# Four blocks of instructions joined into one, and the filler matmuls between the tiles of the first attention left out

**Profile.** The page is one execution under the profiler, slowest core; times in us unless marked ns, Lnnn a source line. Parts: engine busy times, 40 slices in busy tenths (PEclk is TensorE's granted clock), DMA queues, the critical chain, the costliest instruction groups (busy, mean ns, idle before and its releaser), DMA issues. The chain is left out here.

```text
span 268.6 us, 4918 instructions; the slowest of 8 cores (263.0 to 268.6 us)
## 1 busy us (share of the span) xinstructions
PE 216.9 (81%) x1440; PEld 111.9 (42%) x1440; DVE 164.2 (61%) x321; ACT 138.4 (52%) x305; POOL 138.9 (52%) x155
## 2 busy tenths in 40 slices
PE   7838778798897798998855999589869968699982
PEld 2312244333434246745312434235224434379871
DVE  0305868898888852743903619247697931369994
ACT  0535759989979622076005230041045775389880
POOL 1170669999999429600998219880440000048550
PEclk9986779999999689999977757799997999979999
DMA  5796621010101898500002200002100000000000
GB/s 128 207 218 131 182 93 41 1 39 0 43 1 42 235 210 214 174 20 1 4 1 78 78 2 0 0 2 68 59 0 4 2 1 2 0 0 2 1 4 20
DMA packets 17977, 15.52 MB, mean 58 GB/s; under 512 B 3008, under 2 KB 14784, under 8 KB 17952
## 3 DMA queue, kind: packets, MB, share of 16 engines
q1 hardware_dynamic: 17664, 14.70, 21.4%
q0 software_dynamic: 144, 0.39, 0.6%
q10 hardware_dynamic: 144, 0.13, 0.1%
HBM read 11.35 MB, written 0.13 MB: 43 GB/s over the span
## 5 line engine op out<-in xcount | busy, mean ns | idle before, releaser
L588 DVE TENSOR_REDUCE neg_max<-PS 128x2 f32<-128x1024 f32 x32 | 37.7, 1211 | 9.7 <-PE PS L348 9.7
L1402 POOL TENSOR_TENSOR turned<-exp_ring 128x512 f32<-128x512 f32 x14 | 16.9, 1215 | 45.3 <-ACT exp_ring L1365 44.0
L281 POOL TENSOR_TENSOR exp_ring<-exp_ring 128x512 f32<-128x512 f32 x21 | 28.2, 1345 | 3.1
L781 PE MATMUL PS<-warm 128*128 128x512 f16 x85 | 28.1, 457 | 0.3 <-PEq L172 0.3
L348 PE MATMUL PS<-k_stack,q_stack 96*128 96x512 f16 x64 | 20.2, 407 | 9.6 <-ACT exp_ring L515 5.2
L360 PE MATMUL PS<-ident,exp_ring 128*128 128x128 f32 x128 | 21.4, 293 | 6.3 <-POOL exp_ring L281 3.9
L514 ACT ACTIVATE exp_ring<-PS,neg_max 128x512 f32<-128x512 f32 x32 | 22.3, 698 | 7.8 <-DVE neg_max L588 7.7
L360 PEld LDWEIGHTS PS<-ident,exp_ring 128*128 128x128 f32 x128 | 15.2, 148 | 20.3 <-issue 18.9
L218 ACT ACTIVATE turned<-PS 128x512 f32<-128x512 f32 x27 | 16.4, 608 | 12.1 <-PE PS L360 12.0
L153 POOL TENSOR_TENSOR expert_halves<-w_stage,expert_halves 128x512 f16<-128x512 f32 x18 | 21.6, 1198 | 1.9
L515 ACT ACTIVATE exp_ring<-PS,neg_max 128x512 f32<-128x512 f32 x32 | 22.4, 700 | 0.0
(11 more groups left out here) (240 smaller groups left out, 480.4 us busy)
## 6 DMA issues: line engine op xcount, KB each, us to landing
w_stage<-in_fcT SPq DMA_DIRECT2D x8, 256.0 KB, 3.2
k_stack<-in_piwT SPq DMA_DIRECT2D x1, 2048.0 KB, 10.3
w_stage<-in_prT SPq DMA_DIRECT2D x8, 256.0 KB, 2.8
k_stack<-qk_parts SPq DMA_DIRECT2D x7, 128.0 KB, 2.7
q_stack<-o_squared SPq DMA_DIRECT2D x6, 128.0 KB, 2.3
k_stack<-o_squared SPq DMA_DIRECT2D x6, 128.0 KB, 2.3
q_stack<-qk_parts SPq DMA_DIRECT2D x5, 128.0 KB, 5.4
w_stage<-in_patT SPq DMA_DIRECT2D x2, 256.0 KB, 6.9
```

The costliest lines, as they stand in the source:

```text
L281: nc.gpsimd.tensor_tensor(a, a, c, ALU.add).then_inc(joined[1], 1)
L588: nc.vector.tensor_reduce(M.nm0[:, n % 4, :], PS[:, bank:bank + 2, :], AX.X, ALU.max, negate=True).then_inc(maxed, 1)
L781: pe.matmul(PS[:, bank, :], M.warm[:, 0:P], M.warm[:], start=True, stop=True)
L1402: nc.gpsimd.tensor_tensor(M.sq1[u % A.SB], M.r[u % A.RB], M.r[u % A.RB], ALU.mult).then_inc(sq_done, 1)
```

**Starting point.**

| what | value |
|---|---|
| time, median of 2 executions | 275.68 us (270.95 and 280.41) |
| time of the profiled execution | 270.34 us |
| span of its slowest core (core 5) | 268.6 us |
| PE, DVE, ACT, POOL busy | 81%, 61%, 52%, 52% of the span |
| mean granted TensorE clock of the core | 0.902 |
| filler matmuls of the first stage (L379) | 65, 19.7 us busy |
| filler matmuls of the second and third stage (L781, L1091) | 85 and 42 |
| ScalarE table loads | 12, of 1.28 us each |

**Computes.**

```python
# differential attention (layer 0), x is (4, 512, 128)
dots = jnp.einsum('bhqd,bhkd->bhqk', q, k)
attn_w = jax.nn.softmax(dots.astype(jnp.float32), axis=-1)
attn_w = attn_w.reshape(B, H, 2, T, T)
attn_w = attn_w[:, :, 0] - lam * attn_w[:, :, 1]
attn = jnp.einsum('bhqk,bhkd->bhqd', attn_w, v)
rms = jnp.sqrt(jnp.mean(attn * attn, axis=-1, keepdims=True))
attn = gamma * (attn / (rms + EPS)) * (1.0 - LAMBDA_INIT)
...
# the whole
x = _layernorm(x + _L0_attn_ref(x, ...))
x = _layernorm(x + _L0_ffn_ref(x, ...))   # gelu, top-k, softmax, gelu, top-k
x = _layernorm(x + _L1_attn_ref(x, ...))
x = _layernorm(x + _L1_ffn_ref(x, ...))   # top-2 of 8 experts, relu squared
```

**Modification.** The stage functions return one function for each engine, and a single Block at the end calls the four of each engine one after the other. The meetings of all engines between stages are gone. In their place are waits on single semaphores where one stage reads what the one before wrote. `M.fill["tile"]` goes from 2 to 0, and the first stage cuts 10 chunks of weights in place of 11 (the second stage then cuts 5). The diff, with its lines of mere indentation left out and cut to its core:

```diff
-    ctx = ExitStack()
     def sem(name):
-        return ctx.enter_context(nc.semaphore(f"l0_{name}"))
+        return M.ctx.enter_context(nc.semaphore(f"l0_{name}"))
...
-        block = ctx.enter_context(nc.Block())
...
-        @block.scalar
-        def _(act):
+    def scalar(act):
...
             act.wait_ge(rows, NTI // 2)
-            nc.scalar.activation(M.Rb[:, 0:BANK], PS[:, 4, :], ACT.Copy)
+        nc.scalar.activation(M.Rb[:, 0:BANK], PS[:, 4, :], ACT.Copy).then_inc(M.rows_out, 1)
             act.wait_ge(rows, NTI)
-            nc.scalar.activation(M.Rb[:, BANK:2 * BANK], PS[:, 5, :], ACT.Copy)
+        nc.scalar.activation(M.Rb[:, BANK:2 * BANK], PS[:, 5, :], ACT.Copy).then_inc(M.rows_out, 1)
...
+    return Engines(sync, gpsimd, tensor, scalar, vector)
# second stage: gpsimd before ties(0), vector before compare(0)
+        pool.wait_ge(M.rows_out, 2)
...
+        dve.wait_ge(M.rows_out, 2)
# third stage: gpsimd, tensor
+        pool.wait_ge(M.picked, 3)
...
+        pool.wait_ge(M.rstd_out, 1)
...
+        pe.wait_ge(M.turns, 4)
             warm(0, M.fill["l1_start"])
             pe.wait_ge(M.stack1_in, 16 * 5)
             pe.wait_ge(M.low1_in, 16)
+        pe.wait_ge(M.v_added, 1)
# fourth stage: tensor
             for t in range(NQ):
+            pe.wait_ge(M.x3, t + 1)
                 mm = pe.transpose(PS[:, 7, t * P:(t + 1) * P], M.x[:, t, :], M.ident[:])
             mm.then_inc(xT, 1)
             pe.wait_ge(x_hi, 1)
+        pe.wait_ge(M.cut, NCHUNK)
             hidden(0)
# build
-        M.cuts = (3 * 11, 3 * 15, 3 * 19)
+        M.cuts = (3 * 10, 3 * 15, 3 * 19)
...
-        M.fill = dict(start=8, tile=2, norm=16, x1=4, process=4, agg=4, norm2=11, xnT=4, compare=2, acts3=2, l0_end=5, ffn_end=20,
+        M.fill = dict(start=8, tile=0, norm=16, x1=4, process=4, agg=4, norm2=11, xnT=4, compare=2, acts3=2, l0_end=5, ffn_end=20,
...
+        block = ctx.enter_context(nc.Block())
...
+        @block.tensor
+        def _(pe):
+            att0.tensor(pe)
+            ffn0.tensor(pe)
+            att1.tensor(pe)
+            ffn1.tensor(pe)
# the other four engines in the same way
```

More of the change, by code:

```diff
@@ new lines, in layer0_attention, with stack, head_columns, turned_tile @@
+    var, std, x1 = sem("var"), sem("std"), sem("x1")
+    x1T, x_hi, x_lo = sem("x1T"), sem("x_hi"), sem("x_lo")
+    acts, gelu, diag, rows = sem("acts"), sem("gelu"), sem("diag"), sem("rows")
+    def stack(a, g, i):
+        return a[0:SROWS, 4 * g + i, :]
+    first = 2 * A.EARLY
+    def head_columns(bank):
+        return PS[:, bank, 0:NT * H0].rearrange("p (q h) -> p q h", h=H0)
+    def turned_tile(n):
+        g, j, qt = A.tile(n)
+        return M.turned[:, g % 2, j, :, qt * P:(qt + 1) * P]
@@ new lines, in take, with parts @@
+    def take(eng, n):
+        eng.wait_ge(turned, n + 1)
+        if n >= 16 and (n % 8 in (0, 1) or n in A.dve_takes):
+            eng.wait_ge(pv_done, 4 * (n // 8 - 1))
+        src = PS[:, 6, :].rearrange("p (k q) -> p k q", q=P)
+        if n in A.dve_takes:
+            nc.vector.tensor_copy(turned_tile(n), src).then_inc(taken, 1)
+        else:
+            nc.scalar.activation(turned_tile(n), src, ACT.Copy).then_inc(taken, 1)
+    def parts(n):
+        return (M.Pr[:, (2 * n + i) % PRING, :] for i in range(2))
@@ new lines, in gpsimd, with join, square @@
+    def gpsimd(pool):
+        cutter = Cutter(nc, pool, M)
+        def join(n):
+            pool.wait_ge(factor, n // 2 + 1)
+            a, c = parts(n)
+            nc.gpsimd.tensor_scalar(c, c, M.cc[:, n % 8:n % 8 + 1], 1.0, ALU.mult, ALU.mult).then_inc(weighed, 1)
+            pool.wait_ge(weighed, A.pooled.index(n) + 1)
+            nc.gpsimd.tensor_tensor(a, a, c, ALU.add).then_inc(joined[1], 1)
+        def square(g):
+            pool.wait_ge(o_out, g + 1)
+            if g == 0:
+                for last in (2, 3):
+                    wait_stacks(pool, last)
+            nc.gpsimd.tensor_tensor(M.sq[:, g, :], M.o[:, g, :], M.o[:, g, :], ALU.mult).then_inc(squared, 1)
+        nc.gpsimd.memset(M.ones32[:], 1.0)
+        nc.gpsimd.memset(M.ones16[:], 1.0)
+        nc.gpsimd.memset(M.eps2[:], EPS_LN * EPS_LN)
+        nc.gpsimd.memset(M.colb[:], 0.0)
+        for k in range(2):
+            load_low(pool, 0, k)
+        done = 3 * NPAT
+        cutter.steps(0, done)
+        for i, n in enumerate(A.pooled):
+            join(n)
+            if i % 3 != 2 and done < M.cuts[0]:
+                cutter.step(done)
+                done += 1
+            if A.output(n + 1) is not None:
+                square(A.output(n + 1))
+        square(LASTG - 1)
+        cutter.steps(done, M.cuts[0])
@@ new lines, in scalar, with high_qk, take_v, exp @@
+    def scalar(act):
+        def high_qk(g, k):
+            act.wait_ge(qk_ready, 2 * g + k + 1)
+            nc.scalar.activation(M.qk[g][:, 0, k, :], PS[:, A.bank(("qk", g)) + k, :], ACT.Copy, scale=scale).then_inc(hi_done, 1)
+        def take_v(use):
+            act.wait_ge(v_ready, use[1] + 1)
+            bank = A.bank(use)
+            nc.scalar.activation(M.V[:, 2 * use[1]:2 * use[1] + 2, :], PS[:, bank:bank + 2, :], ACT.Copy).then_inc(v_out, 1)
+        def exp(n):
+            g, j, qt = A.tile(n)
+            bank = A.bank(("sc", n))
+            act.wait_ge(maxed, n + 1)
+            if n >= RING:
+                act.wait_ge(turned, n - RING + 1)
+            neg = [M.nm0[:, n % 4, i:i + 1] for i in range(2)]
+            out = list(parts(n))
+            nc.scalar.activation(out[0], PS[:, bank, :], ACT.Exp, bias=neg[0], accum_out=M.s1[:, qt, 2 * g + j:2 * g + j + 1])
+            nc.scalar.activation(out[1], PS[:, bank + 1, :], ACT.Exp, bias=neg[1],
+                                 accum_out=M.s2[:, n % 8:n % 8 + 1]).then_inc(exp_done, 1)
+        def take_output(g):
+            act.wait_ge(pv_done, 4 * (g + 1))
+            nc.scalar.activation(M.o[:, g, :], PS[:, 7, :], ACT.Copy).then_inc(o_out, 1)
+        act.dma_start(M.Wqk[:, 0:1], M.I["Wqk"][:, 0:1]).then_inc(w_first, 16)
+        for use in A.first:
+            if use[0] == "v":
+                take_v(use)
+            else:
+                for k in range(2):
+                    high_qk(use[1], k)
+        act.wait_ge(own, 2)
+        nc.scalar.activation(M.lams[:, 2:4], M.lams[:, 0:2], ACT.Exp).then_inc(lam_e, 1)
+        for n in range(N + A.TURN):
+            if n < N:
+                exp(n)
+            elif n == N:
+                act.wait_ge(ms_copied, A.EARLY)
+                nc.scalar.activation(M.rms[:, :, 0:first], M.rms[:, :, 0:first], ACT.Sqrt).then_inc(rms, 1)
+            use = A.extra.get(n - 1)
+            if use is not None:
+                for k in range(2):
+                    high_qk(use[1], k)
+            g = A.output(n)
+            if g is not None and n >= N:
+                take_output(g)
+            if 0 <= n - A.TURN < N and n - A.TURN not in A.dve_takes:
+                take(act, n - A.TURN)
+            if g is not None and n < N:
+                take_output(g)
+        def root(g):
+            heads = slice(2 * g, 2 * g + 2)
+            act.wait_ge(ms, g + 1)
+            nc.scalar.activation(M.rms[:, :, heads], head_columns(6)[:, :, heads], ACT.Sqrt).then_inc(rms, 1)
+        root(LASTG - 1)
+        act.wait_ge(pv_done, 4 * G)
+        nc.scalar.activation(M.sq[:, LASTG, :], PS[:, 7, :], ACT.Square).then_inc(sq_last, 1)
+        take_output(LASTG)
+        root(LASTG)
+        act.wait_ge(var, 1)
+        nc.scalar.activation(M.std[:], M.mv[:, :, 1], ACT.Sqrt, bias=M.eps[:, 0:1]).then_inc(std, 1)
+        nc.scalar.activation(M.idle[:, 0:1], M.eps[:], ACT.Gelu)
+        act.wait_ge(x1T, 1)
+        nc.scalar.activation(M.x16[:, 0, :], PS[:, 6, :], ACT.Copy).then_inc(x_hi, 1)
+        for n in range(NTI):
+            act.wait_ge(acts, n + 1)
+            if n >= 2:
+                act.wait_ge(gelu, n - 1)
+            nc.scalar.activation(M.junk[n % 2], PS[:, n % 4, :], ACT.Gelu, scale=1.0 / WSCALE,
+                                 accum_out=M.actsum[:, n:n + 1]).then_inc(gelu, 1)
+        act.wait_ge(rows, NTI // 2)
+        nc.scalar.activation(M.Rb[:, 0:BANK], PS[:, 4, :], ACT.Copy).then_inc(M.rows_out, 1)
+        act.wait_ge(rows, NTI)
+        nc.scalar.activation(M.Rb[:, BANK:2 * BANK], PS[:, 5, :], ACT.Copy).then_inc(M.rows_out, 1)
@@ new lines, in sem, with rows @@
+        return M.ctx.enter_context(nc.semaphore(f"l1_{name}"))
+    ready, freed = sem("slot_ready"), sem("slot_freed")
+    cleared = sem("cleared")
+    st_ready, exp_done, pv_done, o_out = sem("st_ready"), sem("exp_done"), sem("pv_done"), sem("o_out")
+    spare_out = sem("spare_out")
+    doubled, oT, cx, cxT, cxT_c, y, own = (sem(n) for n in ("doubled", "oT", "cx", "cxT", "cxT_c", "y", "own"))
+    spread = sem("spread")
+    norm = Norm(nc, M, NQ, sem("var"), sem("std"))
+    def rows(stack, g, j, n):
+        return stack[32 * j:32 * j + n, g, :]
@@ new lines, in tensor, with slot, warm, score_max @@
```

(199 more changed lines are left out.)

1743 lines of the change are left out of this document (710 added, 1033 removed).

**Predicted.** It took nearly full ScalarE, GpSimd and VectorE to bound the first attention's tiles, and single dependent chains the stage borders and what follows. From 270.95 us: -1.1 borders, -2.2 loads, +0.5 fillers gives 268.1 us, range 262.5 to 275.

**Outcome.** Change in run time: +1.5%.

The changed kernel takes 277.47 us (median of 11 executions, 274.13 to 283.67) against 274.39 us for the kernel before, timed beside it (median of 10). The ratio is 1.0153, with a 95% interval of 1.0083 to 1.0223: the kernel became slower by 1.5%. The ratio leaves out executions in which one half of the chip ran at a lower clock, the medians hold them. The profiled execution took 275.71 us, and the mean granted clock of the eight cores lies between 0.806 and 0.871, where the kernel before showed 0.881 to 0.919.

A forecast was written before the change was run, and what follows sets the result against it.

The forecast's parts named there:

- the three borders: Between stages: a semaphore in place of the meeting leaves about 0.1 us, gaining 0.5 + 0.3 + 0.3 = 1.1 us.
- the loads: ScalarE's table loads of 1.28 us beginning each stage after the first: two vanish, one moves, 2.2 us gained.
- The first border: End of ScalarE's last copy to VectorE's first compare: costs 0.68 us, about 0.1 left, 0.5 taken off.
- the move of the experts' load: Third table load: must come back at the expert stage's first exponential; 0.3 us net gain, with a shorter TensorE wait.
- The load of the second stage: First vanishing table load, between TensorE's product and the next step: all 1.28 us on the path.
- The load of the third stage: Second vanishing table load: half counted, 0.6 us gained.
- the likeliest case: First attention's tiles without fillers: the clock may fall in light steps, score and transpose still fit; 0.5 us lost.
- the three groups of products: First attention: a group's four product steps don't fit beside ScalarE at half clock; 3 us each if run so.
- the strongest other way: Without fillers the clock drops ahead of each group of products: +9 - 3.3 gives 276.7 us; no chance of its own.
- the bad case: Each of three groups of products run at half clock, 3 us apiece, +9 us; no chance of its own.
- the chunk of weights moves between two idle stretches of GpSimd: Moving one chunk of weights on GpSimd was counted at 0.
- The strongest way to the other side: Clock drops ahead of each product group without fillers: 276.7 us; slower by over 2% in general had chance 0.14.

**Why the prediction was wrong.**

The forecast was 268.1 us, a gain of 2.8 us, with a range of 262.5 to 275; the kernel took 277.47 us, above that range, and became slower by 1.5% (ratio 1.0153, 1.0083 to 1.0223). The main cause is the sum of three costs: the granted TensorE clock falls where the fillers between the tiles were; a load of four small vectors became slow at the start; and a chunk of weights is now cut on GpSimd beside a step of VectorE that others wait for. Two of them the forecast had at 0.5 us and at nothing, and one it didn't have; together they outweigh a gain that came out near the forecast. Told in the share of the time before (271 us in the runs beside which the parts were timed):

| part | share | us | mean core, us |
|---|---|---|---|
| single block, with a load of the lambda vectors that is quick in both kernels | -1.0% | -2.7 | -2.8 |
| the same load as it was, slow under the single block (1.6% there against 0.5% with four blocks) | +1.1% | +2.9 | +2.3 |
| fillers between the tiles left out | +1.25% | +3.4 | +3.3 |
| one more chunk of weights, the fifth, cut in the second stage and one fewer in the first | +0.95% | +2.6 | +1.3 |
| sum | +2.3% | +6.2 | +4.2 |
| measured for the whole | +1.5% | +4.2 | +4.2 |

The shares and the us beside them come from measured times, with the fillers left out in four blocks and the chunk moved in one. They were timed in different surroundings and don't have to add up; their sum lies just above the interval of the whole. The last column is read from the traces as the mean of the eight cores ("the mean core" below), up to VectorE's last low half. The row of the load is what the changed kernel's start took longer; the other rows lie behind the first exponential, along one chain of kernels: the blocks joined, then the chunk moved, then the fillers left out. That chain adds up by its making (each figure is rounded by itself). With the fillers left out first, they cost 2.7 us and the chunk 1.9. One trace stands behind each kernel, so the single sizes are rough.

- **Borders and table loads: the mechanism was right, and the total came near, in part by luck.** The forecast took off 1.1 us for the three borders (a wait on a semaphore in place of the meeting of all engines) and 2.2 us for the loads. With only the blocks joined, the mean core was 2.8 us faster from its first exponential on, and with a quick lambda load in both kernels the time fell by 2.7 us. Single terms missed both ways. The first border gave 0.6 us, and the move of the experts' load gave 1.2 us at the transposes and took 0.9 back in the stretch behind. The load of the second stage gave 1.0 us ahead of the first spreading product (the matmul with `sel4`), but the stretch behind it, up to the last spreading product, grew by 1.7 us, which the forecast had at nothing. VectorE's second compare has 0.6 us of that: it now comes earlier, while GpSimd still cuts (4.5 us into it and not 3.3), and takes 5.9 us in place of 5.3. The rest lies in steps of TensorE, and its cause was not tested. The load of the third stage had been counted at half; the stretch that holds it and the third border was 2.4 us shorter, more than the 0.9 us counted for the two. The Trainium skill, page "ScalarE: Activation LUTs", section "What ACT_TABLE_LOAD costs", states about 1283 ns for such a load; the trace agrees, with 1.28 us for each of the 12.
- **The fillers: the mechanism was named and its size was too small, by a factor of three to seven.** The step that failed is "I count 0.5 us for the likeliest case". It held that the light tiles, those without a product, fit beside ScalarE even at half clock, and put the loss in the three groups of products into the strongest other way, at 9 us. With the fillers alone left out, in four blocks, the granted clock between 35 and 60 us fell from 0.93 to 0.66 on the slowest cores, the stretch from first to last exponential grew from 67.6 to 70.4 us, and the time by 3.4 us (in one block, with the chunk moved, by 1.4 us, with intervals that overlap). Where the loss fell is about as forecast: 0.6 us at the start of the first group of products and 0.9 at the second, and 0.4 in one place among the light tiles. But a group costs well under 1 us and not 3, and it does so in the usual case. In the changed kernel the clock shows in single instructions: at 40 us two score matmuls and four transposes take 1.01 and 1.06 us, against 0.59 and 0.63 in the kernel before at the full clock; a piece of the product takes 1.97 us at 76 us, and 1.08 three microseconds later. The loss is 1.4 to 3.4 us and not the 9 of the bad case, for the clock comes back between the low stretches (0.61 from 40 to 45 us, 1.00 to 50, 0.53 to 60). The Trainium skill, page "TensorE: Matmul & The Clock Gate", section "What's actually happening", says that TensorE's clock depends on how busy TensorE has been; the trace agrees, with a granted clock of 0.93 where 109 matmuls ran in 25 us and 0.66 where 77 ran.
- **The moved chunk: forecast at 0, measured 2.6 us by the ratios and 1.3 us on the mean core.** The step that failed is "the chunk of weights moves between two idle stretches of GpSimd". GpSimd is idle there, but VectorE isn't: the fifth chunk runs beside VectorE's second compare. With it VectorE's last two instructions of that compare took 1.09 and 1.19 us, and without it 0.68 and 0.42. The compare with its ties took 7.0 us and not 5.9, and it lies on the path; the stretch from the first to the last spreading product, which holds it, grew by 1.6 us. With the fifth chunk cut in the third stage, and the first stage left at 10, the cost was gone (ratio 1.0013 against 1.0101). The Trainium skill, page "SBUF — State Buffer", section "SBUF: two separate sides", says that VectorE and GpSimd share a pair of ports which one of them holds for a whole instruction while the other stands, if VectorE's instruction runs in a 2-port mode, or has two inputs in SBUF and GpSimd's reads SBUF. The trace agrees: VectorE's last instruction has two such inputs and took 1.19 us in place of 0.42 beside one of GpSimd that took 1.40 in place of 1.15.
- **The start: not in the forecast at all.** The step that failed is that the sum has no term ahead of the first border: it takes the start as unchanged. With only the blocks joined, the load of the four lambda vectors, in which 128 partitions read the same 512 bytes, took 160 to 283 ns a packet in place of 29 to 47, from 7.5 to 10.5 us the queues of core 0 moved 75 GB/s in place of 219, and the first exponential came 2.7 us later. In the changed kernel it took 27 and 49 ns on two cores, with the first exponential at 18.8 and 20.6 us, and 81 to 269 ns on six, with it at 22.4 to 26.1. Laying the vectors 128 times in memory made the one-block kernel 1.6% faster (1.0006 to 0.9846) and the four-block one 0.5%. That this load is the cost, and costs more in the kernels with one block, is shown. Why is open, and its size varies from core to core and from kernel to kernel (the first exponential came between 22.3 and 25.1 us on the mean core in the six kernels with one block and this load, whose start is the same): the instructions ahead of it are the same in both kernels, no instruction traffic runs there, and the trace doesn't tell where the data lie in memory. So the cost may belong to this way of joining the blocks, or to something that changed beside it.

The strongest way to the other side, in which the clock drops ahead of each group of products, gave 276.7 us. It had the right sign and lies near the measured time by luck: it had one of the three causes, at 9 us in place of 3.4 or less. It also lies above the range of 262.5 to 275, so the range left out a case that the forecast itself had named.

**What to carry to other kernels.**

A filler matmul that costs nothing at the full clock isn't free to take away: read the share of TensorE's work that goes with it, stretch by stretch, and price in the likeliest case what of the stretch doesn't fit at the lower clock. Before work of GpSimd is moved, look at what VectorE does there; an idle GpSimd is not enough where VectorE is on the path. When a rewrite that changes only the order of things moves the start of a kernel, look at the small loads that many partitions read from one row, and give each partition a row of its own.

**What the runs showed of the hardware.**

- Joining blocks removed two of ScalarE's twelve table loads and moved a third, 1.28 us each. With four blocks the second and the third began with a load, though in one block the same activations run without it, on the table that the load before had brought.
- 128 packets of 512 bytes from one row took 27 to 324 ns each on the mean of a core in the kernels with one block, at most 60 in those with four, and with rows of their own 26 to 40 ns. The instructions ahead of the load are the same in all of them.
- Without the fillers the granted clock of the slowest core was 0.66 from 35 to 60 us, and with them 0.93; two score matmuls took 1.01 us at the lower level and 0.59 at the full clock.
- An instruction of VectorE beside GpSimd took up to 2.8 times as long (0.42 to 1.19 us), and GpSimd's own grew too (1.15 to 1.40 us).
